# Scaling y in two phases and interleaving its transfers in a masked cosine-softmax kernel

## The chip, the cores and the metric

The kernel runs on the 8 cores of one Trainium2 chip. The metric is the device time of the slowest core in microseconds. Every core has five engines with queues of their own: TensorE (PE: matmul, with its weight loads as PEld), VectorE (DVE), ScalarE (ACT), GpSimd (POOL) and SyncE (SP), which issues the transfers here. Each queue runs in order, and semaphores order the queues against each other.

## The reference

```python
h = jnp.maximum(_layernorm(x, axis=-1), 0.0)          # x: 4096 x 128
cos = _l2norm(h) @ _l2norm(y).T                       # y: 4096 x 128
masked = cos + (1.0 - adj) * NEG                      # adj: 4096 x 4096 of 0 and 1, NEG = -1e10
P = jax.nn.softmax(masked, axis=-1)
x = x + 0.5 * (P @ y) + 0.5 * h
```

## The kernel before

Each core takes 512 rows of x, the matching part of adj (8 MB, transposed), and all of y, which it handles as 32 tiles of 128 rows (tile number t), 4 tiles to a batch. `ADJ_STEPS` = 2 tiles of adj come in one transfer of 512 KB. Floating-point values are split into two f16 halves, high and low, so that the matmuls run in f16.

**Ahead of the loop.** DVE and ACT normalize x and the first tiles of y. PE transposes ("turns") them, ACT casts them to the high half (`xt_hi`, `yt_hi`), and DVE subtracts to get the low half (`xt_lo`, `yt_lo`). For y's own values a scale `y_scale` is needed so that f16 holds them: the largest row norm over all of y. Single squares of tiles 0 to 15 and two 1024-column squares of the late groups (16 to 24 on ACT, 24 to 32 on DVE, L352 and L468) give `bounds_y`; DVE takes the maximum per partition (`ymax_p`) and spreads it on a diagonal (`ymax_diag`), PE sums that over the partitions, DVE takes `ymax_all` (L481), and POOL raises it to the power -0.5 (`y_scale`, L255). With it ACT writes the high half of y's values `v` (L305), and DVE the low half (L406).

**The loop** runs over t. PE computes `score(t + 5)` (three 512-column matmuls into one of five PSUM banks, `SLOTS`; for a tile in `WALL_STEPS` a fourth, the wall, L564), in each fourth step a turn of the batch two ahead (L596), and then the sums of tile t: for each of four row tiles three matmuls (high weights by high values, high by low, low by high) into PSUM (L585 to L588). ACT does exp(t) (L311) and the high weights w_hi(t - 2) (L322), one yt_hi cast and one v high half per batch. DVE does mask(t) (L415), the low weights w_lo(t - 2) (L422), yt_lo (L402) and v's low half (L406) per batch. A mask multiplies exp's result by adj. A tile in `WALL_STEPS` has none: there POOL computes adj - 1 (`absent`, L241), and the wall matmul adds a very negative number before exp.

**What orders it.** All of the order is written out by hand: each queue's code is a loop over t with tables of steps. `score(t)` waits for w_lo(t - 5), whose bank it takes over, the sums of t for w_lo(t) and for the batch's v. POOL runs its own list: the powers (L221), unit vectors of y (L230), absences, and eight folds that add y's batches into `y_fold` for a term at the end (L236). SP issues x in two transfers, y in five (tiles 0 to 4, 4 to 8, and three of 8 tiles), then adj in sixteen, without a wait. At the end PE adds the term `y_total` (L601), and DVE divides and adds the residual.

## Time and profile before

| | |
|---|---|
| median (lowest, highest of 2 runs) | 75.16 us (74.41, 75.92) |
| profiled execution | 74.75 us |
| its span, slowest core (core 5) | 72.9 us |
| spans of all cores | 70.7 to 72.9 us |
| busy on core 5: PE, DVE, ACT, POOL | 59.0, 57.9, 51.2, 44.9 us |
| DMA | 11.10 MB, done by about 39 us |

The span runs from a core's first instruction to its last; the execution's own time lies 1.85 us above that of the slowest core. Times below are microseconds from the span's start. Busy shares are averages over the start, the loop's first part and its last part, which have different limits, so the stretches have to be read apart. A duration in a row includes a tail that the next instruction of the same engine overlaps: the distance between two starts is what an instruction costs its queue.

### The profile page before, as it was taken

How to read it: one execution, taken by the hardware profiler on the slowest of the kernel's cores; microseconds unless marked ns; L12 is line 12 of the kernel's file. 1: busy time of each engine (PE TensorE's matmuls, PEld its weight loads, DVE VectorE, ACT ScalarE, POOL GpSimd, SP SyncE). 2: the span in 40 equal slices, each digit the busy share in tenths (PEclk: the TensorE clock that was granted, in tenths of full speed). 3: DMA queues.
4: the chain of work that ended last, by engine and by line, in shares of the span. 5: the costliest groups of instructions: out<-in, count | busy, mean ns of one | idle time of the engine just before them, and what ended most of it. 6: DMA issues, size and time to landing. Idle time of an engine off the chain costs nothing.

```text
span 72.9 us, 1570 instructions; the slowest of 8 cores (70.7 to 72.9 us)
## 1 busy us (share of the span) xinstructions
PE 59.0 (81%) x549; PEld 39.4 (54%) x549; DVE 57.9 (79%) x122; ACT 51.2 (70%) x119; POOL 44.9 (62%) x58
## 2 busy tenths in 40 slices
PE   0399057966485986999999799999999999999900
PEld 0132034231163654867877586687767677699900
DVE  0390088699499999999999999996996997989460
ACT  6150768987249997498699839959998988983000
POOL 5705082799963574999979999999001999500000
PEclk9999996599999999999999999999999999999999
DMA  0969998999999999999720000000000000000012
GB/s 4 191 130 204 265 321 353 382 389 348 292 328 357 315 321 344 324 368 324 272 90 0 0 0 0 4 0 9 0 0 0 0 0 9 0 0 0 0 56 88
DMA packets 3607, 11.10 MB, mean 152 GB/s; under 512 B 400, under 2 KB 912, under 8 KB 3600
## 3 DMA queue, kind: packets, MB, share of 16 engines
q1 hardware_dynamic: 3600, 11.01, 47.2%
q8 instruction: 4, 0.07, 0.3%
q14 instruction: 3, 0.02, 0.2%
HBM read 10.75 MB, written 0.26 MB: 151 GB/s over the span
## 4 chain that ended last, share of the span: by engine, by line
PE 41%; DVE 19%; POOL 11%; issue 10%; DMA 8%; ACT 5%; SPq 1%; DVEq 0%; POOLq 0%
DMA y_sb<-y 8%; POOL unit_scale_y L221 7%; PE sums L587 6%; PE sums L585 6%; DVE w_lo L422 6%; PE sums L588 6%; PE scores L554 5%; DVE scores L415 5%; PE scores L557 5%; PE scores L560 5%; POOL unit_y L230 4%; PE turned L596 2%; PE scores L564 2%; DVE sumsq_y L397 2%; DVE yt_lo L402 2%
## 5 line engine op out<-in xcount | busy, mean ns | idle before, releaser
L587 PE MATMUL sums<-v,w_hi 128*128 128x128 f16 x128 | 23.5, 222 | 0.0
L585 PE MATMUL sums<-v,w_hi 128*128 128x129 f16 x128 | 23.5, 220 | 0.0
L588 PE MATMUL sums<-v,w_lo 128*128 128x129 f16 x128 | 23.4, 219 | 0.0
L422 DVE SCALAR_TENSOR_TENSOR w_lo<-scores,w_hi 128x512 f16<-128x512 f32 x32 | 21.4, 680 | 1.3 <-ACT w_hi L322 1.1
L311 ACT ACTIVATE scores<-scores 128x512 f32<-128x512 f32 x32 | 18.9, 594 | 1.5 <-PE scores L564 1.0
L322 ACT ACTIVATE w_hi<-scores 128x512 f16<-128x512 f32 x32 | 18.9, 598 | 1.3 <-DVE scores L415 1.3
L554 PE MATMUL scores<-xt_hi,yt_hi 128*128 128x512 f16 x32 | 12.7, 396 | 2.6 <-DVE w_lo L422 2.1
L587 PEld LDWEIGHTS sums<-v,w_hi 128*128 128x128 f16 x128 | 12.5, 97 | 2.6
L585 PEld LDWEIGHTS sums<-v,w_hi 128*128 128x128 f16 x128 | 12.4, 97 | 2.6
L588 PEld LDWEIGHTS sums<-v,w_lo 128*128 128x128 f16 x128 | 12.7, 99 | 0.0
L560 PE MATMUL scores<-xt_hi,yt_lo 128*128 128x512 f16 x32 | 12.6, 395 | 0.0
L557 PE MATMUL scores<-xt_lo,yt_hi 128*128 128x512 f16 x32 | 12.6, 395 | 0.0
L415 DVE TENSOR_TENSOR scores<-scores,adj 128x512 f32<-128x512 f32 x18 | 12.3, 689 | 0.4 <-ACT scores L311 0.2
L241 POOL TENSOR_SCALAR absent<-adj 128x512 bf16<-128x512 f32 x14 | 9.6, 688 | 4.0 <-DMA adj<-adj_t 3.9
L221 POOL TENSOR_TENSOR unit_scale_y<-floored_y,neg_half 128x8 f32<-128x8 f32 (+2 forms) x6 | 8.3, 1385 | 4.7 <-DVE floored_y L392 4.6
L236 POOL TENSOR_TENSOR y_fold<-y_fold,y_sb 128x512 f32<-128x512 f32 x8 | 10.1, 1267 | 0.1
L406 DVE SCALAR_TENSOR_TENSOR v<-y_sb,y_scale,v 128x512 f16<-128x512 f32 (+2 forms) x9 | 8.9, 990 | 1.1 <-ACT v L305 1.1
L230 POOL TENSOR_TENSOR unit_y<-y_sb,unit_scale_y 128x512 f32<-128x512 f32 (+1 forms) x8 | 8.4, 1047 | 0.3
L302 ACT CAST yt_hi<-turned 128x512 f16<-128x512 f32 x7 | 4.1, 585 | 4.7 <-PE turned L596 4.7
L305 ACT ACTIVATE v<-y_sb,y_scale 128x512 f16<-128x512 f32 (+2 forms) x9 | 6.0, 676 | 1.3 <-POOL y_scale L255 1.3
L607 PE MATMUL scores<-warm 128*128 128x512 f16 x10 | 4.4, 626 | 3.0 <-DMA x_sb<-x 3.0
L564 PE MATMUL scores<-absent,wall 128*128 128x512 bf16 x14 | 5.3, 379 | 0.9 <-POOL absent L241 0.9
(79 smaller groups left out, 69.1 us busy)
## 6 DMA issues: line engine op xcount, KB each, us to landing
adj<-adj_t SPq DMA_DIRECT2D x16, 512.0 KB, 17.4
y_sb<-y SPq DMA_DIRECT2D x3, 512.0 KB, 9.9
y_sb<-y SPq DMA_DIRECT2D x2, 256.0 KB, 6.4
x_sb<-x SPq DMA_DIRECT2D x2, 128.0 KB, 2.2
out<-result SPq DMA_DIRECT2D x2, 128.0 KB, 1.7
```

Source lines behind the costliest of these rows:

```text
L221: pool.tensor_tensor(unit_scale_y[:, t0:t1], floored_y[:, t0:t1], neg_half[:, t0:t1], ALU.pow).then_inc(y_scales_done, 1)
L230: pool.tensor_tensor(unit_y[:, b % 2, j0:], y_sb[:, t0:t1, :], unit_scale_y[:, t0:t1].unsqueeze(2).to_broadcast([P, t1 - t0, D]), ALU.mult ...
L311: act.activation(weights_of(t), scores[t % SLOTS][:], ACT.Exp, scale=1.0 / SCALE ** 2).then_inc(exp_ready, 1)
L322: act.activation(w_hi[:, t % W_SLOTS, :], weights_of(t), ACT.Copy, scale=PSCALE).then_inc(hi_ready, 1)
L415: dve.tensor_tensor(weights_of(t), weights_of(t), adj[:, t, :], ALU.mult).then_inc(masked, 1)
L422: dve.scalar_tensor_tensor(w_lo[:, t % W_SLOTS, :], weights_of(t), PSCALE, w_hi[:, t % W_SLOTS, :], ALU.mult, ALU.subtract).then_inc(lo_re ...
L554: pe.matmul(s[:], yt_hi[:, tile], xt_hi[:], start=True, stop=False)
L557: pe.matmul(s[:], yt_hi[:, tile], xt_lo[:], start=False, stop=False)
L560: last = pe.matmul(s[:], yt_lo[:, tile], xt_hi[:], start=False, stop=t not in WALL_STEPS)
L585: pe.matmul(bank[:, o:o + ACC_W], hi, high, start=(t == 0 and j % PER_BANK == 0), stop=False, skip_group_check=True)
L587: pe.matmul(bank[:, o:o + D], hi, low, start=False, stop=False, skip_group_check=True)
L588: return pe.matmul(bank[:, o:o + ACC_W], lo, high, start=False, stop=(t == MT - 1), skip_group_check=True)
```

## The change

- **Transfers.** x comes in one transfer and y's tiles 0 to 7 in one of 4 KB per partition. The other three of y alternate with the first three of adj.
- **Two-phase scale.** The first scale is the bound over tiles 0 to 7 (`SCALE_TILES`), taken as soon as their squares are there, and holds for v of those tiles. The second, over all of y, is computed inside the loop (bound at t = 7, maximum at t = 8) and holds for tiles from 8 on. Between tile 7 and 8 DVE multiplies the sums in PSUM by the ratio of the two (`rescale`, t = 10). ACT now squares both late groups, at t = 4 and 6; the single squares of tiles 8 to 15 move into the loop as well.
- **v's low half** from batch 1 on is made by POOL in two instructions (`v_low`: a scaled copy, then a subtraction), batch 0's stays on DVE.
- **Folds** move from POOL (eight of 4 tiles) to DVE (four reductions over 8 tiles at t = 15, 18, 20, 22).
- **Walls** go from 14 tiles (4, 6, ..., 30) to 12 (14, 16, 17, ..., 31), and are added in a step of their own, 3 tiles ahead; scores run 4 ahead instead of 5, still in five banks.
- **Steps.** Turns, casts and v's high halves follow tables instead of a rule by fours.

```diff
-AHEAD = SLOTS
+AHEAD = SLOTS - 1
...
-Y_CHUNKS = ((0, 4), (4, 8), (8, 16), (16, 24), (24, 32))
+Y_CHUNKS = ((0, 8), (8, 16), (16, 24), (24, 32))
...
+SCALE_TILES = 8
...
-FLOOR_GROUPS = ((0, 4), (4, 8), (8, 16)) + LATE_GROUPS
-SCALE_GROUPS = ((0, 2), (2, 4), (4, 8), (8, 16)) + LATE_GROUPS
+FLOOR_GROUPS = ((0, 4), (4, 8), (8, 12), (12, 16)) + LATE_GROUPS
+SCALE_GROUPS = ((0, 2), (2, 4), (4, 8), (8, 12), (12, 16)) + LATE_GROUPS
...
-WALL_STEPS = (4, 6, 8, 10, 12, 14, 16, 18, 20, 22, 24, 26, 28, 30)
-WALLS_AHEAD = 4
+WALL_TILES = (14, 16, 17, 19, 20, 22, 23, 25, 26, 28, 29, 31)
...
-LATE_STEPS = (5, 11)
-FLOOR_STEPS = (6, 12)
-DEV_STEPS = (22, 23)
-SCALE_STEPS = (8, 14)
-FOLD_STEPS = (10, 12, 15, 18, 20, 23, 25, 27)
+TURN_STEPS = {2: 2, 6: 3, 9: 4, 13: 5, 17: 6, 21: 7}
+CAST_STEPS = {5: 2, 9: 3, 12: 4, 16: 5, 20: 6, 24: 7}
+V_STEPS = {3: 1, 8: 2, 11: 3, 15: 4, 19: 5, 23: 6, 27: 7}
+DEV_STEPS = {15: 1, 22: 2, 23: 3}
+VAR_STEP = 24
+FOLDS = 4
+FOLD_STEPS = (15, 18, 20, 22)
...
-            for i in range(2):
-                tiles = slice(i * NT // 2, (i + 1) * NT // 2)
-                sp.dma_start(x_sb[:, tiles, :], x[:, tiles, :]).then_inc(x_landed[i], 16)
-            for i, (t0, t1) in enumerate(Y_CHUNKS):
+            def load_y(i):
+                t0, t1 = Y_CHUNKS[i]
                 sp.dma_start(y_sb[:, t0:t1, :], y[:, t0:t1, :]).then_inc(y_landed[i], 16)
-            for k in range(MT // ADJ_STEPS):
+            sp.dma_start(x_sb[:], x).then_inc(x_landed, 16)
+            load_y(0)
+            load_adj(0)
+            load_y(1)
+            load_adj(1)
+            load_y(2)
+            load_adj(2)
+            load_y(3)
+            for k in range(3, MT // ADJ_STEPS):
                 load_adj(k)
...
+            def scale(i):
+                pool.wait_ge(ymax_done, i + 1)
+                pool.tensor_tensor(y_scale[:, i:i + 1], ymax_all[:], neg_half[:, 0:1], ALU.pow).then_inc(y_scale_done, 1)
+            def v_low(b):
+                pool.wait_ge(v_hi_done, b + 2)
+                if b > 1:
+                    pool.wait_ge(v_low_done, b - 1)
+                pool.tensor_scalar(scaled_y[:], batch(y_sb, b), scale_of(b * BATCH), 0.0, ALU.mult,
+                                   ALU.add).then_inc(scaled_done, 1)
+                pool.wait_ge(scaled_done, b)
+                pool.tensor_tensor(batch(v, b)[:, :, D + 1:VW], scaled_y[:], batch(v, b)[:, :, 0:D],
+                                   ALU.subtract).then_inc(v_low_done, 1)
...
             y_scales(2)
             to_unit(1)
+            scale(0)
             y_scales(3)
             to_unit(2)
...
-            pool.wait_ge(ymax_done, 1)
-            pool.tensor_tensor(y_scale[:], ymax_all[:], neg_half[:, 0:1], ALU.pow).then_inc(y_scale_done, 1)
-            for i in range(WALLS_AHEAD):
-                absences(i)
-            for t in range(1, MT):
-                b = t // BATCH + 2
-                if t % BATCH == 2 and 2 < b < BATCHES:
-                    to_unit(b)
-                if t in WALL_STEPS and WALL_STEPS.index(t) + WALLS_AHEAD < len(WALL_STEPS):
-                    absences(WALL_STEPS.index(t) + WALLS_AHEAD)
-                if t in SCALE_STEPS:
-                    y_scales(SCALE_STEPS.index(t) + 4)
-                if t in FOLD_STEPS:
-                    fold(FOLD_STEPS.index(t))
-                if t == 25:
-                    pool.wait_ge(var_done, 1)
-                    pool.tensor_tensor(half_rstd[:], var4[:], neg_half[:, 0:NT],
-                                       ALU.pow).then_inc(half_rstd_done, 1)
-            half, folds = BATCH, BATCHES + 1
+            v_low(1)
+            y_scales(4)
+            to_unit(3)
+            scale(1)
+            v_low(2)
+            y_scales(5)
+            to_unit(4)
+            v_low(3)
...
+            absences(14)
+            absences(16)
+            to_unit(5)
+            absences(17)
+            y_scales(6)
+            absences(19)
...
-                y_squares(4 + 4 * i, 8 + 4 * i)
-            t0, t1 = LATE_GROUPS[0]
-            act.wait_ge(y_landed[[c0 for c0, _ in Y_CHUNKS].index(t0)], 16)
-            act.activation(squares_y[:, t0:t1, :], y_sb[:, t0:t1, :], ACT.Square, scale=1.0 / SCALE,
-                           accum_out=bounds_y[:, EARLY_TILES:EARLY_TILES + 1]).then_inc(y_group_act, 1)
+                if i == 0:
+                    y_squares(4, 8)
             exp_scores(0)
             exp_scores(1)
...
+            act.wait_ge(y_scale_done, 1)
+            v_hi(0, 1)
+            weights_hi(0)
+            v_hi(1, BATCH)
             y_hi(1)
             exp_scores(2)
-            weights_hi(0)
-            act.wait_ge(y_scale_done, 1)
-            v_hi(0, 1)
-            v_hi(1, BATCH)
+            y_squares(8, 12)
             for t in range(LAG + 1, MT):
                 exp_scores(t)
                 weights_hi(t - LAG)
+                if t == 4:
+                    late_squares(0)
+                if t == 6:
+                    late_squares(1)
+                if t in CAST_STEPS:
+                    y_hi(CAST_STEPS[t])
+                if t in V_STEPS:
+                    if t == 8:
+                        act.wait_ge(y_scale_done, 2)
+                    v_hi(V_STEPS[t] * BATCH, (V_STEPS[t] + 1) * BATCH)
                 if t in DEV_STEPS:
-                    deviations(NT - 2 + DEV_STEPS.index(t))
-                if t % BATCH == 0 and t // BATCH + 1 < BATCHES:
-                    y_hi(t // BATCH + 1)
-                if t % BATCH == 1:
-                    v_hi(t - 1, t - 1 + BATCH)
+                    deviations(DEV_STEPS[t])
...
+            def fold(i):
+                tiles = slice(i * MT // FOLDS, (i + 1) * MT // FOLDS)
+                dve.tensor_reduce(y_fold[:, i, :], y_sb[:, tiles, :].rearrange("p t d -> p d t"), AX.X,
+                                  ALU.add).then_inc(folded, 1)
...
+            def y_bound(cols, step):
...
+            def rescale(i):
...
+                if i == 0:
+                    dve.wait_ge(summed_early, 1)
+                else:
+                    dve.wait_ge(summed, SCALE_TILES)
+                row_sums = sums[i][:, 0:PER_BANK * ACC_W].rearrange("p (j w) -> p j w", w=ACC_W)[:, :, 0:D]
+                dve.tensor_scalar(row_sums, row_sums, scale_ratio[:, 0:1], None, ALU.mult).then_inc(rescaled, 1)
...
-                if i == 0:
-                    y_squares(8, 14)
+            first_lo(0)
             y_floor(1)
-            y_squares(14, 16)
+            y_bound(SCALE_TILES, 0)
+            first_lo(1)
+            y_max(sums[0], 0)
+            mask(0)
+            v_lo(0, 1, 1)
+            weights_lo(0)
+            y_lo(1)
+            mask(1)
+            v_lo(1, BATCH, 2)
+            dve.wait_ge(y_scale_done, 1)
+            dve.reciprocal(y_rscale[:, 0:1], y_scale[:, 0:1]).then_inc(y_rscale_done, 1)
+            mask(2)
             y_floor(2)
...
-            mask(0)
-            dve.wait_ge(ymax_spread, 1)
-            dve.tensor_reduce(ymax_all[:], sums[0][:, 0:P], AX.X, ALU.max).then_inc(ymax_done, 1)
-            y_lo(1)
-            weights_lo(0)
-            v_lo(0, 1, 1)
-            v_lo(1, BATCH, 2)
-            mask(1)
-            mask(2)
-            weights_lo(1)
...
             for t in range(LAG + 1, MT):
                 mask(t)
-                if t - LAG > 1:
-                    weights_lo(t - LAG)
-                if t in LATE_STEPS:
-                    late_sumsq(LATE_STEPS.index(t))
-                if t in FLOOR_STEPS:
-                    dve.wait_ge(y_late_sumsq, FLOOR_STEPS.index(t) + 1)
-                    y_floor(FLOOR_STEPS.index(t) + 3)
-                if t == 24:
+                if t == 8:
+                    y_max(turned, 1)
+                weights_lo(t - LAG)
...
+                if t in CAST_STEPS:
+                    y_lo(CAST_STEPS[t])
+                if t == 4:
+                    y_squares(8, 14)
+                if t == 5:
+                    y_squares(14, 16)
+                    y_floor(3)
+                if t == 7:
+                    dve.wait_ge(y_group_act, 2)
+                    y_bound(EARLY_TILES + len(LATE_GROUPS), 1)
+                if t == 9:
+                    late_sumsq(0)
+                    dve.wait_ge(y_late_sumsq, 1)
+                    y_floor(4)
+                    dve.wait_ge(y_scale_done, 2)
+                    dve.wait_ge(y_rscale_done, 1)
+                    dve.tensor_tensor(scale_ratio[:], y_scale[:, 1:2], y_rscale[:, 0:1], ALU.mult).then_inc(ratio_done, 1)
+                    dve.reciprocal(y_rscale[:, 1:2], y_scale[:, 1:2]).then_inc(y_rscale_done, 1)
+                if t == 10:
+                    dve.wait_ge(ratio_done, 1)
+                    rescale(0)
+                    rescale(1)
+                if t == 11:
+                    dve.wait_ge(y_rscale_done, 2)
+                    dve.tensor_scalar(out_scale[:], y_rscale[:, 1:2], 0.5, None, ALU.mult).then_inc(out_scale_done, 1)
+                if t == 13:
+                    late_sumsq(1)
+                    dve.wait_ge(y_late_sumsq, 2)
+                    y_floor(5)
+                if t in FOLD_STEPS:
+                    fold(FOLD_STEPS.index(t))
+                if t == VAR_STEP:
...
-                b = t // BATCH + 1
-                if t % BATCH == 0 and b < BATCHES:
-                    y_lo(b)
-                if t % BATCH == 1:
-                    v_lo(t - 1, t - 1 + BATCH, t // BATCH + 2)
...
-                if t in WALL_STEPS:
-                    pe.wait_ge(wall_ready, 1)
-                    pe.wait_ge(absent_done, WALL_STEPS.index(t) + 1)
-                    last = pe.matmul(s[:], wall[:], absent[:, WALL_STEPS.index(t), :], start=False, stop=True)
-                last.then_inc(scores_ready, 1)
+                last = pe.matmul(s[:], yt_lo[:, tile], xt_hi[:], start=False, stop=t not in WALL_TILES)
+                if t not in WALL_TILES:
+                    last.then_inc(scores_ready, 1)
...
-                elif t == 1 or t % BATCH == 0:
-                    pe.wait_ge(v_ready, t // BATCH + 2)
+                elif t == 1:
+                    pe.wait_ge(v_ready, 2)
+                elif t % BATCH == 0:
+                    pe.wait_ge(v_low_done, t // BATCH)
...
             pe.wait_ge(x_hi_done, 1)
             score(0)
+            pe.wait_ge(ymax_step, 2)
+            pe.matmul(sums[0][:, 0:P], ones[:], ymax_diag[:], start=True, stop=True).then_inc(ymax_spread, 1)
             score(1)
             turn(1)
             score(2)
-            pe.wait_ge(ymax_step, 2)
-            pe.matmul(sums[0][:, 0:P], ones[:], ymax_diag[:], start=True, stop=True).then_inc(ymax_spread, 1)
             score(3)
-            score(4)
+            pe.wait_ge(wall_ready, 1)
             for t in range(MT):
-                if t + AHEAD < MT:
+                if t + AHEAD - 1 in WALL_TILES:
+                    add_wall(t + AHEAD - 1)
+                if 0 < t < MT - AHEAD:
                     score(t + AHEAD)
-                if t % BATCH == 0 and t // BATCH + 2 < BATCHES:
-                    turn(t // BATCH + 2)
-                if t == 0:
-                    pe.wait_ge(ymax_done, 1)
                 if t < MT - 2:
+                    if t == 0:
+                        pe.wait_ge(ymax_done, 1)
                     values_ready(t)
                     for j in range(NT):
+                        if t == SCALE_TILES and j % PER_BANK == 0:
+                            pe.wait_ge(rescaled, j // PER_BANK + 1)
                         last = add_values(t, j)
+                        if t == SCALE_TILES - 1 and j == PER_BANK - 1:
+                            last.then_inc(summed_early, 1)
                     last.then_inc(summed, 1)
+                if t == 0:
+                    score(AHEAD)
+                if t == 5:
+                    pe.wait_ge(ymax_step, 4)
+                    pe.wait_ge(y_split, 4)
+                    pe.matmul(turned[:, 0:P], ones[:], ymax_diag[:], start=True, stop=True).then_inc(ymax_spread, 1)
+                if t in TURN_STEPS:
+                    if t == 6:
+                        pe.wait_ge(ymax_done, 2)
+                    turn(TURN_STEPS[t])
```

DVE's queue before, from ymax_all (the maximum over partitions of y's bound) to the low half of batch 1; `scores` is the bank of the masked tile, `v` the scaled values:

```order
L481 TENSOR_REDUCE ymax_all<-sums0 128x1
L402 TENSOR_TENSOR yt_lo<-turned,yt_hi 128x512
L422 SCALAR_TENSOR_TENSOR w_lo<-scores0,w_hi 128x512
L406 SCALAR_TENSOR_TENSOR v<-y_sb,y_scale,v 128x128
L406 SCALAR_TENSOR_TENSOR v<-y_sb,y_scale,v 128x3x128
L415 TENSOR_TENSOR scores1<-scores1,adj 128x512
```

And DVE's queue now, from the same instruction on:

```order
L473 TENSOR_REDUCE ymax_all<-sums0 128x1
L490 TENSOR_TENSOR scores0<-scores0,adj 128x512
L455 SCALAR_TENSOR_TENSOR v<-y_sb,y_scale,v 128x128
L497 SCALAR_TENSOR_TENSOR w_lo<-scores0,w_hi 128x512
L451 TENSOR_TENSOR yt_lo<-turned,yt_hi 128x512
L490 TENSOR_TENSOR scores1<-scores1,adj 128x512
L455 SCALAR_TENSOR_TENSOR v<-y_sb,y_scale,v 128x3x128
```

The mask of tile 0 now stands behind ymax_all, and v's low half of tile 0 ahead of w_lo(0). DVE's queue now at t = 8 to 10, where the second maximum, the ratio and the rescale stand (the first row is mask(8)):

```order
L490 TENSOR_TENSOR scores3<-scores3,adj 128x512
L473 TENSOR_REDUCE ymax_all<-turned 128x1
L497 SCALAR_TENSOR_TENSOR w_lo<-scores1,w_hi 128x512
L490 TENSOR_TENSOR scores4<-scores4,adj 128x512
```

Nothing of this stood there before; mask(8) itself is new, since tile 8 had a wall. POOL's queue before, from the unit vectors of batch 1 on:

```order
L230 TENSOR_TENSOR unit_y<-y_sb,unit_scale_y 128x512
L221 TENSOR_TENSOR unit_scale_y<-floored_y,neg_half 128x8
L230 TENSOR_TENSOR unit_y<-y_sb,unit_scale_y 128x512
L255 TENSOR_TENSOR y_scale<-ymax_all,neg_half 128x1
L241 TENSOR_SCALAR absent<-adj 128x512 x5
```

And now, from the same place:

```order
L247 TENSOR_TENSOR unit_y<-y_sb,unit_scale_y 128x512
L259 TENSOR_TENSOR y_scale<-ymax_all,neg_half 128x1
L238 TENSOR_TENSOR unit_scale_y<-floored_y,neg_half 128x4
L247 TENSOR_TENSOR unit_y<-y_sb,unit_scale_y 128x512
L266 TENSOR_SCALAR scaled_y<-y_sb,y_scale 128x512
L269 TENSOR_TENSOR v<-scaled_y,v 128x4x128
```

y_scale moved ahead of the powers and unit vectors of batch 2, and the absences made way for v's low half.

## Rows read from the trace of the kernel before

**Rows 1.** Stretches, core 5: length, busy us (instructions) per engine, PE clock, DMA share, GB/s

```profile
22.00:41.90 19.90, 17.79 (x187) 12.55 (x185) 19.70 (x32) 17.20 (x33) 16.04 (x18) 1.00 0.73 247
41.90:69.50 27.60, 27.56 (x312) 21.21 (x312) 23.75 (x39) 21.29 (x44) 15.42 (x16) 1.00 0.01 1
```

**Rows 2.** Timeline, DVE and PE, core 5: start, duration, engine, line, operation [idle before]

```profile
41.14 0.68 DVE L422 SCALAR_TENSOR_TENSOR w_lo<-scores,w_hi 128x512 f16<-128x512 f32 x1
41.88 0.39 PE L554 MATMUL scores<-xt_hi,yt_hi 128*128 128x512 f16 x1 [0.41 <-DVE w_lo L422]
...
42.53 0.60 PE L596 MATMUL turned<-ident,unit_y 128*128 128x128 f32 x4
42.97 0.22 PE L585 MATMUL sums<-v,w_hi 128*128 128x129 f16 x1
...
43.66 0.38 PE L554 MATMUL scores<-xt_hi,yt_hi 128*128 128x512 f16 x1
```

**Rows 3.** Timeline around the scale of y, core 5

```profile
17.54 0.28 DVE L481 TENSOR_REDUCE ymax_all<-sums 128x1 f32<-128x128 f32 x1
...
18.96 0.55 POOL L255 TENSOR_TENSOR y_scale<-ymax_all,neg_half 128x1 f32<-128x1 f32 x1
...
19.98 0.35 DVE L406 SCALAR_TENSOR_TENSOR v<-y_sb,y_scale,v 128x128 f16<-128x128 f32 x1 [0.96 <-ACT v L305]
```

**Rows 4.** Timeline of the start, core 5

```profile
12.95 0.16 DVE L392 TENSOR_SCALAR floored_y<-bounds_y 128x4 f32<-128x4 f32 x1
...
13.23 0.63 PE L554 MATMUL scores<-xt_hi,yt_hi 128*128 128x512 f16 x1
...
14.27 1.04 POOL L230 TENSOR_TENSOR unit_y<-y_sb,unit_scale_y 128x512 f32<-128x512 f32 x1
```

**Rows 5.** Landings: y's issues on core 5, the page's issues, core 0's ACT timeline

```profile
L192 SPq DMA_DIRECT2D y_sb<-y x5: 422/429/623, 1.6 to 3.5; - x5
...
DMA to landing us min/median/max: 6.1/7.5/10.8
...
y_sb<-y SPq DMA_DIRECT2D x2, 256.0 KB, 6.4
...
10.52 0.31 ACT L296 ACTIVATE squares_y<-y_sb 128x128 f32<-128x128 f32 x1 [0.53 <-DMA y_sb<-y]
```

**Rows 6.** Timeline of DVE in the loop, core 5

```profile
24.56 0.68 DVE L402 TENSOR_TENSOR yt_lo<-turned,yt_hi 128x512 f16<-128x512 f32 x1
25.16 0.69 DVE L415 TENSOR_TENSOR scores<-scores,adj 128x512 f32<-128x512 f32 x1
...
26.36 1.21 DVE L397 TENSOR_REDUCE sumsq_y<-squares_y 128x8 f32<-128x1024 f32 x1
27.48 0.74 DVE L406 SCALAR_TENSOR_TENSOR v<-y_sb,y_scale,v 128x512 f16<-128x512 f32 x1
```

**Rows 7.** Timeline, a low half on DVE beside a fold on POOL

```profile
39.42 1.79 DVE L406 SCALAR_TENSOR_TENSOR v<-y_sb,y_scale,v 128x512 f16<-128x512 f32 x1
...
39.41 1.27 POOL L236 TENSOR_TENSOR y_fold<-y_fold,y_sb 128x512 f32<-128x512 f32 x1
```

**Rows 8.** Timeline of ACT in the loop, core 5

```profile
24.79 0.74 ACT L305 ACTIVATE v<-y_sb,y_scale 128x512 f16<-128x512 f32 x1
25.40 0.62 ACT L311 ACTIVATE scores<-scores 128x512 f32<-128x512 f32 x1
```

**Rows 9.** Timeline, a wall and what follows it on ACT

```profile
59.63 0.38 PE L564 MATMUL scores<-absent,wall 128*128 128x512 bf16 x1
...
60.05 0.58 ACT L311 ACTIVATE scores<-scores 128x512 f32<-128x512 f32 x1 [0.25 <-PE scores L564]
60.54 0.59 ACT L322 ACTIVATE w_hi<-scores 128x512 f16<-128x512 f32 x1
```

**Rows 10.** Timeline, ymax_diag on core 5, then on core 1

```profile
16.74 0.29 DVE L478 TENSOR_SCALAR ymax_diag<-ident,ymax_p 128x128 bf16<-128x128 f32 x1
...
15.27 1.03 DVE L478 TENSOR_SCALAR ymax_diag<-ident,ymax_p 128x128 bf16<-128x128 f32 x1
```

100 lines of the change are left out of this document (60 added, 40 removed).

## The prediction

> **What bounds the kernel now.** I read the profiled execution of the slowest core first by stretches. From 22 to 41.9 us DVE (VectorE) is busy 19.70 of 19.90 us; from 41.9 to 69.5 us it is PE (TensorE), with 27.56 of 27.60 [rows 1]. So there are two stages behind the start: one that DVE's queue paces and one that PE's queue paces. The waits say the same: PE stands before a score's first matmul until DVE's w_lo releases it. The last such wait ends when w_lo of tile 12 is done: DVE starts it at 41.14, PE starts score 17 at 41.88 and hardly waits again [rows 2]. I call that moment the hand-over. What happens before it counts only through the time at which DVE gets through w_lo(12); what happens after it only through PE's remaining work.
>
> Before DVE's stage lies the start. The y maximum needs all 32 tiles of y, so DVE's ymax_all comes at 17.54, POOL (GpSimd) then ends unit_y and makes y_scale at 18.96 [rows 3], and only then can v and the first sums follow. This is what the change goes after.
>
> **Term 1, the early scale: -3.9 us.** The first scale now needs tiles 0 to 7 alone. On DVE the squares of tiles 12 and 13 that stood ahead of floored_y of group 1 (12.95, [rows 4]) are gone; it can run at about 12.1, ymax_p and ymax_diag follow until 12.7. PE's spread matmul stands behind score(0), whose matmuls end where score(1) begins, at 13.23 [rows 4]. So ymax_all comes at about 13.6 rather than 17.54.
>
> **Term 2, y's tiles 0 to 7 in one transfer: +1.0 us.** The smallest time from issue to landing of a y transfer is 6.1 us, and the two of 256 KB have a median of 6.4, so the second took 6.7 [rows 5]. Issued at 1.6 and some 0.4 later, they landed at 7.7 and 8.8. The same 768 KB with x now land as a whole before ACT may square the first tile: +1.0 us on this core. Below: one x issue instead of two sends y 0.4 us earlier, and if that is passed on in full the term is +0.6. Above: on core 0 ACT waits for tiles 4 to 7 until 10.52 [rows 5]; if the slowest core starts there, the term is +2.7. I take +1.0, since the profiled core is the slowest already.
>
> **Term 3, DVE's work from ymax_all to the end of w_lo(12): +2.5 us.** DVE instructions follow each other closer than their durations: 24.56 to 25.16 is 0.60 us for a 512-column one, 26.36 to 27.48 is 1.12 for a late sum of squares [rows 6]. Before, behind ymax_all: 13 w_lo, 8 masks and 4 yt_lo (25 x 0.60 = 15.0), two late sums 2.25, low halves of v 0.3 + 0.65 + 0.65 + 1.45 + 1.7 = 4.75, small ones 0.4: 22.4. The last low half is 1.79 us because it lies beside POOL's fold [rows 7]. After: 14 masks (no tile below 14 has a wall now), 13 w_lo, 4 yt_lo: 31 x 0.60 = 18.6; two late sums 2.25; low halves of batch 0 only, 0.95; four single squares 0.85; second bound and maximum 0.6; scale ratio, reciprocals, floors, out_scale 0.95; two rescales of 256 columns in PSUM 0.75: 24.95. Low halves leaving (-3.8) are outweighed by six masks (+3.6) and the new small work (+2.7). No row shows a rescale: from nothing to 0.6 each (a 512-column instruction). The folds come at t = 15 to 22, past the hand-over, where DVE is busy 23.75 of 27.60 [rows 1]; four at the late sum's 1.12 us, 4.5, less three masks (1.8) and four low halves, fit. If a fold over strided tiles took twice as long, up to 1 us would come through.
>
> **Term 4, DVE's waits in the same span: +2.8 us.** Before there are about 1.3 us of them, 0.96 of it for v's high half [rows 3]. After, walked along the queues:
> - until exp(0): 0.35.
> - for v(0): POOL makes y_scale behind unit_y of batch 1, which ran at 14.27 for 1.04 [rows 4] and can run 0.9 earlier, so until 14.4, the power 0.55 [rows 3] until 14.95; ACT has exp(1) in hand until 15.4 and then v(0), 0.4 by my estimate from the 0.74 of a whole batch [rows 8]. DVE is idle from 14.8 to 15.8: 1.0; for w_hi(0) 0.25; for yt_hi(1), now behind v, 0.4.
> - t = 5: ACT has four squares and a 1024-column one before exp(5): 0.35.
> - t = 9: the second scale. DVE's second ymax_all, POOL's power 0.55 [rows 3], then ACT's v of batch 2 (24.79 to 25.40 is 0.61, [rows 8]), then exp(9) 0.55, and only then mask(9). That is 1.85 with the handshakes, against 0.6 of own work (w_lo(6)): 1.25. Queued behind ACT's wait are exp(9), w_hi(7), yt_hi(3), and DVE waits for all of them.
> - t = 12: y_lo(4), whose turn comes late on PE: 0.5.
>
> Sum 4.1; less 1.3 it is +2.8. Below, ACT's and POOL's order could leave them hidden: 0.
>
> So w_lo(12) is done 3.9 - 1.0 - 2.5 - 2.8, which is 2.4 us, **later** than before.
>
> **Term 5, PE's work behind the hand-over: +0.85 us.** A score is 41.88 to 42.53, 0.65; a turn 0.44; the sums of a tile 42.97 to 43.66, 0.69 [rows 2]; a wall, one 512-column matmul, is a third of a score, 0.21. Scores (15), sums (20) and turns (3) left at that point are the same, but 11 walls are left instead of 7: 4 x 0.21. The two walls fewer in all are saved earlier, where PE waits anyway.
>
> **Term 6, walls now 3 tiles ahead: +0.4 us.** A wall at 59.63 lets exp start at 60.05, w_hi at 60.54 for 0.59 [rows 9], and w_lo behind it takes 0.68 [rows 2]: 2.3 us from wall(t+3) to sums(t+1). PE has wall, score, sums, score in between: 2.2. Where a turn (0.44) lies there, the yt_hi cast on ACT waits for it and holds exp. Three turns and four uncovered walls at 0.05 each and 0.1 to 0.3 for a turn make 0 to 1.2; I take 0.4.
>
> **The transfers** cost nothing else: adj pairs 0 to 2 come earlier in the queue, y's last quarter later, but ACT needs it at t = 6, beyond 20 us. POOL's low halves (0.65 and 1.27 by its neighbours, the latter a fold's duration [rows 7]) have at least 3 us from v's high half to the sums that need them.
>
> **Sum:** -3.9 + 1.0 + 2.5 + 2.8 + 0.85 + 0.4 = +3.65. The profiled execution took 74.75 us, its span 72.9; 74.75 + 3.65 = **78.4 us**. The median shown, 75.16, is 0.4 above that execution, so this is 4.3% above the median.
>
> **A rule weighed.** On core 1 ymax_diag took 1.03 us; on the slowest core it is 0.29 [rows 10]. The Trainium skill (SBUF — State Buffer, Who interferes with whom) says that a DVE instruction with two SBUF inputs, or a tensor_scalar in a 2-port mode, shares a port pair with GpSimd, and whoever comes second blocks for the whole instruction. By that rule the new second ymax_diag and the four squares at t = 4 and 5, beside a POOL that now carries the low halves, would be held.
>
> **Rivals.**
> - *The waits of term 4 stay hidden* (25%): ACT's and POOL's queues run slightly ahead of my walk, as small differences in exp's start would allow. Then 78.4 - 2.8 = 75.6, within 2%. For it: ACT is idle 2.7 of the 19.90 us now [rows 1]. Against: the chain at t = 9 has no slack in it.
> - *Faster: the early start is carried through* (13%). PE is busy 17.79 of 19.90 in DVE's stage [rows 1], so PE and not DVE might pace the new one. It loses its five early walls there, and terms 3 and 4 would vanish: 74.75 - 3.9 + 1.0 + 0.85 = 72.7. It decides from the point where DVE has idle tenths between 20 and 40 us while PE has none, or where terms 3 and 4 together stay below 0.6 us.
> - *Slower still* (12%): DVE held beside POOL as on core 1: 0.75 for the second ymax_diag [rows 10] and 0.75 over four squares, 79.9; or the slowest core's tiles 0 to 7 land as on core 0: 78.4 + 1.7 = 80.1.
> - The forecast itself 50%, with 76.8 to 79.4 as its own range.
>
> **From this the numbers.** 2% is about what a measurement of this kernel can tell from no change. Slower by over 2% is the forecast and the last rival: 0.62; within 2% 0.25; faster 0.13. The range leaves out the fast rival and a little of the top: 74.8 to 80.4.
>
> **What would show it.** Right: y_scale at about 15 to 16 us and first sums at about 18; ACT's v of batch 2 waiting for POOL's y_scale, then DVE waiting for exp(9) for over 1 us; DVE solid up to w_lo(12), done at 43 to 45; PE solid from there for 28 us. Wrong: w_lo(12) done before 41, masks and w_lo not back to back, or PE idle again past 45 us behind w_hi or exp, which would make term 6 the largest.

## The result, and the profile after

| | before | changed |
|---|---|---|
| median (lowest, highest) | 74.85 us (74.14, 75.92; 10 runs) | 86.29 us (84.71, 87.14; 11 runs) |
| profiled execution | 74.75 us | 86.31 us |
| span of the slowest core | 72.9 us (core 5) | 84.3 us (core 1) |

The changed kernel takes 1.143 times as long (95% interval 1.130 to 1.157). The prediction had 78.4 us. Nine of these eleven executions, and the profiled one, ran in a slower state and are not in the ratio, which therefore rests on the other two and lies below 86.29/74.85. Amounts below go by the ratios; one point (1% of before) is 0.75 us. Most of the ratios' intervals reach 1 to 1.8 points to either side, so by an estimate from them a difference of under 2 points between two runs is not clear of the noise.

From the page of the changed kernel, its busy time and the slices of PE, DVE and the granted clock:

```profile
PE 62.5 (74%) x548; PEld 40.0 (47%) x548; DVE 59.3 (70%) x127; ACT 52.2 (62%) x121; POOL 44.2 (52%) x63
...
PE   0096199684795986539987999896299999995930
...
DVE  0092377489999957998099989939996367385470
...
PEclk9999957999999999995799999999956999999999
```

PE has holes in the middle and a clock that falls twice there (1.2 instead of 2.4 GHz for over a slice each time). The two stretches that answer to [rows 1], cut at the end of w_lo(12), core 1 (stretch and length; busy PE, PEld, DVE, ACT, POOL; granted clock, DMA share, GB/s):

```profile
22.00:45.90 23.90, 18.80 (x175) 12.37 (x172) 20.00 (x46) 16.99 (x35) 14.71 (x17) 0.93 0.59 198
45.90:81.00 35.10, 31.24 (x316) 21.81 (x316) 25.91 (x38) 22.15 (x46) 20.43 (x26) 0.95 0.00 1
```

The first stretch ends 4.0 us later than before, and DVE, busy 19.70 of 19.90 us before, is now idle for 3.9 of 23.9. The second, where PE had 0.04 us of idle time, is 7.5 us longer, with PE busy for 3.7 us more and idle for 3.9, at the lower clock for part of it, and DVE idle for 9.2. So no engine bounds it any more; engines wait for each other. The waits of core 1 (engine, line, releaser: us in total, times, longest):

```profile
ACT yt_hi L344 <- PE turned L684: 8.5, 5, 4.8
PE sums L673 <- DVE w_lo L497: 8.3, 10, 2.2
ACT scores L359 <- PE scores L650: 6.3, 7, 2.5
DVE yt_lo L451 <- ACT yt_hi L344: 5.0, 4, 2.2
DVE w_lo L497 <- ACT w_hi L370: 4.5, 7, 1.2
...
PE sums L673 <- DVE sums L482: 2.2, 1, 2.2
```

The same waits in the kernel before, core 5:

```profile
ACT yt_hi L302 <- PE turned L596: 4.7, 6, 1.5
...
DVE w_lo L422 <- ACT w_hi L322: 1.1, 3, 0.6
...
DVE yt_lo L402 <- ACT yt_hi L302: 0.8, 2, 0.6
```

The start came as it should. These rows answer to [rows 3] and [rows 4]:

```profile
12.99 0.17 DVE L441 TENSOR_SCALAR floored_y<-bounds_y 128x4 f32<-128x4 f32 x1
...
14.05 0.29 DVE L473 TENSOR_REDUCE ymax_all<-sums 128x1 f32<-128x128 f32 x1 [0.17 <-PE sums L715]
...
15.32 0.55 POOL L259 TENSOR_TENSOR y_scale<-ymax_all,neg_half 128x1 f32<-128x1 f32 x1
...
16.34 0.35 DVE L455 SCALAR_TENSOR_TENSOR v<-y_sb,y_scale,v 128x128 f16<-128x128 f32 x1 [1.03 <-ACT v L347]
```

ymax_all comes 3.5 us earlier and y_scale 3.6. Then tile 8 (PE, ACT and DVE of core 1, in order of time):

```profile
34.51 0.38 PE L642 MATMUL scores<-xt_hi,yt_lo 128*128 128x512 f16 x1
37.14 0.22 PE L673 MATMUL sums<-v,w_hi 128*128 128x129 f16 x1 [2.25 <-DVE sums L482]
...
38.48 0.63 PE L639 MATMUL scores<-xt_lo,yt_hi 128*128 128x512 f16 x1
...
40.62 0.77 PE L684 MATMUL turned<-ident,unit_y 128*128 128x128 f32 x4
...
41.43 0.59 ACT L344 CAST yt_hi<-turned 128x512 f16<-128x512 f32 x1 [4.80 <-PE turned L684]
...
42.05 0.69 DVE L451 TENSOR_TENSOR yt_lo<-turned,yt_hi 128x512 f16<-128x512 f32 x1 [2.23 <-ACT yt_hi L344]
```

PE stands 2.25 us for the rescaled sums. Behind that, matmuls run at half the clock. turn(4) comes behind the sums of tile 9, and ACT and then DVE stand until it has passed. On three of the eight cores (2, 4 and 6) PE stands as long, but the granted clock is 1.00 from 34 to 42 us, and DVE waits for the same turn a third as long. Core 4:

```profile
40.48 0.69 DVE L451 TENSOR_TENSOR yt_lo<-turned,yt_hi 128x512 f16<-128x512 f32 x1 [0.76 <-ACT yt_hi L344]
```

On the other five the clock is 0.79 over these 8 us, and the wait is 1.92 to 2.23 us. So some 1.5 us of core 1's 2.23 belong to the clock and 0.76 to the place of the turn. A wait and a turn like these come again in the second stretch, with a fold right behind (tiles 17 to 20; DVE, PE, ACT):

```profile
56.78 0.69 DVE L451 TENSOR_TENSOR yt_lo<-turned,yt_hi 128x512 f16<-128x512 f32 x1 [1.06 <-ACT yt_hi L344]
57.39 1.90 DVE L461 TENSOR_REDUCE y_fold<-y_sb 128x128 f32<-128x1024 f32 x1
59.20 0.69 DVE L490 TENSOR_TENSOR scores<-scores,adj 128x512 f32<-128x512 f32 x1
...
60.54 0.23 PE L673 MATMUL sums<-v,w_hi 128*128 128x129 f16 x1 [2.22 <-DVE w_lo L497]
...
61.69 0.58 ACT L359 ACTIVATE scores<-scores 128x512 f32<-128x512 f32 x1 [2.52 <-PE scores L650]
```

DVE waits 1.06 us for the turn, folds for 1.90, masks, and only then makes the w_lo on which PE stands; the wall behind those sums holds ACT's exp for 2.52 us.

### The profile page after: what moved, and what is told of

Same layout as the page of the kernel before. It is cut to its first block, busy times and chain, and to the rows that moved or that the text cites. A ratio compares the mean times of both kernels' runs of the same rounds, so it can differ in the third digit from the quotient of the medians.

```text
span 84.3 us, 1575 instructions; the slowest of 8 cores (80.5 to 84.3 us)
## 1 busy us (share of the span) xinstructions
PE 62.5 (74%) x548; PEld 40.0 (47%) x548; DVE 59.3 (70%) x127; ACT 52.2 (62%) x121; POOL 44.2 (52%) x63
## 4 chain that ended last, share of the span: by engine, by line
PE 33%; issue 18%; DVE 17%; POOL 11%; DMA 9%; ACT 7%; DVEq 1%; SPq 0%; POOLq 0%; ACTq 0%
DMA y_sb<-y 9%; PE sums L673 6%; DVE w_lo L497 6%; PE sums L675 5%; PE sums L676 5%; POOL unit_y L247 4%; POOL unit_scale_y L238 4%; PE scores L636 3%; PE scores L639 3%; PE scores L642 3%; DVE scores L490 3%; DVE sumsq_y L446 3%; PE turned L684 2%; PE scores L650 2%; DVE y_fold L461 2%
## 5 line engine op out<-in xcount | busy, mean ns | idle before, releaser
L673 PE MATMUL sums<-v,w_hi 128*128 128x129 f16 x128 | 24.9, 228 | 10.8 <-DVE w_lo L497 8.3
L675 PE MATMUL sums<-v,w_hi 128*128 128x128 f16 x128 | 24.8, 229 | 0.0
L676 PE MATMUL sums<-v,w_lo 128*128 128x129 f16 x128 | 24.8, 226 | 0.0
L490 DVE TENSOR_TENSOR scores<-scores,adj 128x512 f32<-128x512 f32 x20 | 13.8, 692 | 2.4 <-ACT scores L359 2.4
L238 POOL TENSOR_TENSOR unit_scale_y<-floored_y,neg_half 128x4 f32<-128x4 f32 (+2 forms) x7 | 7.7, 1103 | 13.8 <-DVE floored_y L441 13.8
L266 POOL TENSOR_SCALAR scaled_y<-y_sb,y_scale 128x512 f32<-128x512 f32 x7 | 4.8, 692 | 9.6 <-ACT v L347 9.6
L451 DVE TENSOR_TENSOR yt_lo<-turned,yt_hi 128x512 f16<-128x512 f32 x7 | 4.8, 688 | 5.0 <-ACT yt_hi L344 5.0
L269 POOL TENSOR_TENSOR v<-scaled_y,v 128x512 f16<-128x512 f32 x7 | 8.0, 1143 | 0.6
L461 DVE TENSOR_REDUCE y_fold<-y_sb 128x128 f32<-128x1024 f32 x4 | 7.7, 1918 | 0.0
L254 POOL TENSOR_SCALAR absent<-adj 128x512 bf16<-128x512 f32 x12 | 7.3, 617 | 0.0
## 6 DMA issues: line engine op xcount, KB each, us to landing
y_sb<-y SPq DMA_DIRECT2D x4, 512.0 KB, 10.6
```

The lines of the kernel that those rows point to most:

```text
L238: pool.tensor_tensor(unit_scale_y[:, t0:t1], floored_y[:, t0:t1], neg_half[:, t0:t1], ALU.pow).then_inc(y_scales_done, 1)
L490: dve.tensor_tensor(weights_of(t), weights_of(t), adj[:, t, :], ALU.mult).then_inc(masked, 1)
L673: pe.matmul(bank[:, o:o + ACC_W], hi, high, start=(t == 0 and j % PER_BANK == 0), stop=False, skip_group_check=True)
L675: pe.matmul(bank[:, o:o + D], hi, low, start=False, stop=False, skip_group_check=True)
L676: return pe.matmul(bank[:, o:o + ACC_W], lo, high, start=False, stop=(t == MT - 1), skip_group_check=True)
```

## The experiments

### The folds

Theory A: the four folds on DVE are a main cause. Edit of the changed kernel:

```diff
-                if t in FOLD_STEPS:                  # DVE, 4 reductions over 8 tiles
-                    fold(FOLD_STEPS.index(t))
+            fold(1)                                  # POOL, 7 additions of 4 tiles
+            fold(2)
...
```

> The changed kernel with its four folds of y taken off DVE and put back on POOL (seven additions of a batch in POOL's idle places). Theory A: the second half is long because DVE's folds take 1.9 us each, twice the 1.1 us of the late sum of squares by which I priced them, and one of them delays w_lo(19), makes PE wait 2.2 us and lets its clock fall. It expects 7.7 us less on DVE, no 2.2 us wait at t = 19, and 82 to 83 us instead of 86.3. Theory B: the walls added 3 tiles ahead couple the queues and would still cost the time: 85.5 to 86.3. If the folds hold only the one wait, 84.

Measured: 82.24 us, ratio 1.104 (1.093 to 1.115), 3.9 points less. That is theory A's number. The reverse, the change's folds put into the kernel before:

> The kernel before with y's folds as four strided reductions on VectorE at steps 15, 18, 20 and 22, as in the change, in place of its eight additions on GpSimd. If the folds' price of some 1.9 us each is not hidden in the second stage by any slack (theory A): 78 to 79.5 us, as much as they cost the changed kernel. If the changed kernel only pays so much since its walls stand late and its ring of scores is one shorter, and the kernel before hides them as the prediction said of 1.1 us folds: 74.7 to 76 us.

Measured: 77.91 us, ratio 1.042 (1.026 to 1.058). DVE of that run, core 0, from its second fold to its third:

```profile
45.70 1.92 DVE L421 TENSOR_REDUCE y_fold<-y_sb 128x128 f32<-128x1024 f32 x1
47.54 0.68 DVE L408 TENSOR_TENSOR scores<-scores,adj 128x512 f32<-128x512 f32 x1
48.13 1.27 DVE L415 SCALAR_TENSOR_TENSOR w_lo<-scores,w_hi 128x512 f16<-128x512 f32 x2
49.33 0.68 DVE L395 TENSOR_TENSOR yt_lo<-turned,yt_hi 128x512 f16<-128x512 f32 x1
49.93 1.92 DVE L421 TENSOR_REDUCE y_fold<-y_sb 128x128 f32<-128x1024 f32 x1
```

No wait stands in these rows: here DVE itself is the bound. Before, it was busy 23.75 of 27.60 us [rows 1]; with four folds at 1.84 (45.70 to 47.54) it would be 31.1, 3.5 more than 27.6, and 3.1 are measured. In the changed kernel DVE has 9.2 us of idle time in that stretch, and yet folds cost 2.9 us (3.9 points). So DVE's time alone does not explain the price there, and next the length was changed:

```diff
-FOLD_STEPS = (15, 18, 20, 22)
+FOLD_STEPS = (15, 15, 18, 18, 20, 20, 22)
...
-                dve.tensor_reduce(y_fold[:, i, :], y_sb[:, tiles, :].rearrange("p t d -> p d t"), AX.X,
+                dve.tensor_tensor(y_fold[:], first, batch(y_sb, b), ALU.add).then_inc(folded, 1)
```

> The changed kernel with the folds still on VectorE at steps 15, 18, 20 and 22, as seven contiguous additions of four tiles (two, two, two and one) in place of four strided reductions of 1.9 us. By the masks, which are of the same shape, an addition takes 0.69 us: 1.3 us for two. If it is the length of each stop that costs: 1.3 in place of 1.9 us and 0.7 at the last, so 3.0 us less on VectorE, and the time falls by 1.5 to 3 us, to 83.3 to 84.8 us. If a stop of any length costs as much, since it delays the next w_lo by a place in the order: 85.5 to 86.3 us. If the prediction's size was the only fault (folds of 1.1 us are hidden): near 82.3 us.

Measured: 85.89 us, ratio 1.154 (1.138 to 1.170): no gain. But the four stops together were only some 1.0 us shorter (6.3 instead of 7.3), where 3.0 were expected. DVE and POOL of core 7 at step 15:

```profile
46.48 1.14 DVE L462 TENSOR_TENSOR y_fold<-y_sb 128x512 f32<-128x512 f32 x1
47.66 1.06 DVE L462 TENSOR_TENSOR y_fold<-y_fold,y_sb 128x512 f32<-128x512 f32 x1
...
47.07 1.12 POOL L266 TENSOR_SCALAR scaled_y<-y_sb,y_scale 128x512 f32<-128x512 f32 x1
```

Two additions took 2.2 us here, each beside POOL's work. The assumed 0.69 each was wrong, so this run doesn't decide between length and place.

### The walls

```diff
-                if t not in WALL_TILES:
-                    last.then_inc(scores_ready, 1)
+                if t in WALL_TILES:
+                    last = pe.matmul(s[:], wall[:], absent[:, i, :], start=False, stop=True)
+                last.then_inc(scores_ready, 1)
...
-                if t + AHEAD - 1 in WALL_TILES:
-                    add_wall(t + AHEAD - 1)
```

> The changed kernel with each wall added together with its score, 4 tiles ahead instead of 3, and POOL's absences one place earlier. Theory B: the wait of exp for a wall (6.3 us on ACT in the changed kernel) goes and with it 2.5 to 4 us: 82.5 to 84. Theory A (folds): the folds still stand ahead of w_lo, the walls give under 1 us: 85.3 to 86.3.

Measured: 85.18 us, ratio 1.138 (1.123 to 1.154): half a point, inside the interval. With the folds edit together:

> The changed kernel with both edits of the earlier runs at once: the folds added on GpSimd again (-4.05 us alone) and each wall added with its score, four tiles ahead (-1.1 us alone). If the two causes are separate the gains add: about 81 us. If the walls are hidden behind the folds' delays, they count more once these are gone: 79 to 80.3 us, and the first square sums wait for w_hi less than the 8.7 us in ten waits that the trace with folds on GpSimd showed. If the walls only moved the wait elsewhere: 82 us, as the folds alone.

Measured: 81.25 us, ratio 1.090 (1.080 to 1.100), 5.3 points below the change and 1.4 below the folds alone, with intervals that overlap. And the look-ahead alone, in the kernel before (`AHEAD = SLOTS - 1`):

> The kernel before with scores four tiles ahead instead of five and nothing else of the change; each wall is still added with its score. If the look-ahead of four tiles costs by itself: 76 to 77.5 us, with waits for w_hi of 0.5 us or more in the second stage. If what costs is that the change adds the wall a further tile behind its score: within 0.4 us of before, 74.8 to 75.2 us.

Measured: 74.92 us, ratio 1.003 (0.998 to 1.008). In that kernel four scores ahead cost nothing that shows; with the change's later walls and turns it wasn't tried.

### The rescale and the clock behind it

> The changed kernel without the rescale of the sums between tile 7 and 8 (this part of the computation is left out), so PE doesn't wait for it before the sums of tile 8. In the changed kernel PE waits 2.25 us there, its clock is halved right behind, turn(4) comes late and DVE waits 2.2 us for it. Theory C, that this wait and the clock behind it cost the first half: 2 to 3 us less, 83.5 to 84.5. If PE only waits for w_lo(8) instead: 0.8 us less, 85.5.

Measured: 83.72 us, ratio 1.124 (1.109 to 1.139), 1.9 points less, at the edge of the noise. PE and the stretch around it on core 6:

```profile
36.47 0.23 PE L671 MATMUL sums<-v,w_hi 128*128 128x129 f16 x1 [1.76 <-DVE w_lo L497]
...
34.00:42.00 8.00, 6.02 (x60) 3.79 (x58) 7.07 (x15) 5.17 (x11) 6.67 (x8) 1.00 0.28 102
```

PE still stands 1.76 us, for w_lo(8), but the clock stays at its upper level there, on all eight cores. Is it the 0.5 us more of waiting or the clock that costs? This run keeps the wait and fills it:

```diff
+                    if t == SCALE_TILES:
+                        pe.wait_ge(y_split, 5)
+                        for _ in range(9):
+                            pe.matmul(turned[:], warm[:, 0:P], warm[:], start=True, stop=True)
```

> The changed kernel with nine idle 512-column matmuls on TensorE ahead of the sums of tile 8, from the landing of v of the fifth tile of the second batch on, so that TensorE is busy while it waits 2.25 us for the rescaled sums. If the clock that fell behind this wait is what made turn(4) late: the granted clock stays at its upper level from 37 to 41 us, the sums of tile 8 take 0.9 instead of 1.1 us and the scores behind 0.22 apart instead of 0.43, turn(4) is done at about 39 instead of 40.6, VectorE's wait for yt_lo falls from 2.23 to about 0.6 us, and the time falls by 1.5 to 2 us, to about 84.5 us. If the wait itself is the cost and not the clock: 86 us or more, with turn(4) as late as before.

Measured: 84.47 us, ratio 1.132 (1.119 to 1.145), 1.1 points less, inside the intervals. The stretch behind the wait, in the changed kernel on core 1 and then in this one on core 5 (columns as above):

```profile
37.20:40.60 3.40, 3.40 (x27) 2.56 (x28) 2.63 (x6) 0.00 (x0) 3.32 (x5) 0.55 0.04 16
```

```profile
36.60:40.60 4.00, 4.00 (x47) 3.04 (x48) 3.24 (x7) 1.20 (x3) 3.92 (x6) 1.00 0.05 14
```

The clock stayed at its upper level, here and on all eight cores. turn(4) was done at 39.4 instead of 41.4, which is 1.5 us less behind the first sums of tile 8 (36.57 and 37.14), and DVE's wait for it was 0.76 instead of 2.23. By the traces, then, most of the rescale's price was the clock; the measured times agree, but their intervals overlap. With folds on POOL, each wall with its score and no rescale:

> The changed kernel with folds on GpSimd, each wall with its score, and no rescale (left out, so the sums of tiles 0 to 7 keep the first scale). If the three causes add (-5.0 for the first two, -2.6 for the rescale): 78.4 to 79 us, and what is left against before is some 4 us from the start, the exp waits and the transfers. If the rescale's cost lies partly under that of folds and walls: 79.5 to 81 us. If the rest is small: below 77.5 us.

Measured: 79.88 us, ratio 1.072 (1.061 to 1.083): 7.1 points, and 3.9 + 1.4 + 1.9 are 7.2. They add, within the noise.

### The transfers

The change's transfers in the kernel before, whole and then without the interleaving:

> The kernel before with the transfers of the change alone (x in one, y's tiles 0 to 7 in one, y alternating with adj). My prediction priced the late start of the first squares at +1.0 us. The y maximum also needs the last quarter of y, which now lands behind three adj transfers (1 MB to 1.5 MB later, some 2.5 to 3 us). Theory: 76 to 78 us, by +1.0 to +3.0. Rival: the start is hidden, 74.5 to 75.5.

> The kernel before with x in one transfer and y's tiles 0 to 7 in one, and all of y ahead of the adjacency as before: the change's transfers without the interleaving. All of the change's transfers cost 2.5 us in this kernel. If the merged first transfers are what costs (term T2 of the prediction, 1.0 us for y and 0 for x): 75.8 to 77.3 us. If it is the interleaving, since this kernel's one scale needs all 32 tiles of y before the first sums: at most 75.2 us here, and the 2.5 us came with the later y tiles.

Measured: 77.26 us, ratio 1.037 (1.027 to 1.047), and 75.11 us, 1.008 (1.003 to 1.012). The merged first transfers cost 0.6 us (0.2 to 0.9), the interleaving 2.2, since one scale over all of y has to wait for the last quarter. Core 0 of the first run:

```profile
DVE squares_y L475 <- DMA y_sb<-y: 3.9, 1, 3.9
...
PE sums L637 <- DVE ymax_diag L485: 3.1, 1, 3.1
```

In the changed kernel, with the old transfers:

> The changed kernel with the transfers of before: x in two, y's tiles 0 to 3 and 4 to 7 apart, the adjacency behind all of y. In the kernel before the new transfers alone cost 2.5 us. If they cost the changed kernel the same through the start (VectorE waits for y's first tiles): 83.8 to 85 us. If two-phase scales hide most of it, since only tiles 0 to 7 are needed for the first scale: 85.3 to 86.3 us. If the old order delays the adjacency that the first values need: above 86.5 us.

Measured: 87.43 us, ratio 1.164 (1.152 to 1.177), 2.1 points more, with intervals that overlap. The number lies where the third reading had it, above 86.5. The first sums started at 17.5 us on core 0, no earlier to speak of than the changed kernel's 17.8, and DVE waited 3.2 us for adj. So in the changed kernel the new transfers are no part of the loss; the interleaving wasn't taken back by itself there.

### The turns

By now 7 points had no cause. Among the longest waits of the first section are those for yt_hi and yt_lo behind a turn. In the kernel before, turn(b) stands behind score(4b-3) and ahead of the sums of tile 4b-8, so it needs w_lo(4b-8), whose bank that score takes over; in the change it stands behind the sums of tile 4b-7 (for b from 4 on), which need w_lo(4b-7). The cast on ACT and yt_lo on DVE stayed at step 4b-4 (DVE's stands right behind w_lo(4b-6)). Theory D: that leaves DVE one w_lo and one mask of its own to do while w_lo(4b-7) goes round through sums, turn and cast, where before it had two of each.

```diff
-TURN_STEPS = {2: 2, 6: 3, 9: 4, 13: 5, 17: 6, 21: 7}
+TURN_STEPS = {2: 2, 6: 3, 8: 4, 12: 5, 16: 6, 20: 7}
```

> The changed kernel with the turns of batches 4 to 7 one step earlier on TensorE: behind the sums of tiles 8, 12, 16 and 20 in place of 9, 13, 17 and 21. In the change VectorE meets yt_lo of a batch right behind the w_lo that the turn's own sums wait for, so it stands while sums, turn and cast go round (5.0 us in four waits, 2.23, 1.06, 1.46 us among them). If this round trip is a cause of its own (theory D): the waits fall to under 0.5 us each and the time by 1.5 to 3 us, to 83.3 to 84.8 us. If the wait only moves to the next w_lo, since scores and walls are as late as before: at most 0.5 us less, 85.8 to 86.3 us.

Measured: 82.73 us, ratio 1.115 (1.104 to 1.127), 2.8 points less. Its waits on core 4, against 8.5 and 5.0 us above:

```profile
ACT yt_hi L344 <- PE turned L684: 3.0, 2, 2.8
...
DVE yt_lo L451 <- ACT yt_hi L344: 0.6, 2, 0.3
```

And the reverse, in the kernel before and with nothing else: the turns behind the sums of tile 4b-7, as in the change. (Batch 3, which the change turns and casts a step later still, moves here too, with its cast in place; so five turns move and not four.)

```diff
-                if t % BATCH == 0 and t // BATCH + 2 < BATCHES:
-                    turn(t // BATCH + 2)
...
                     last.then_inc(summed, 1)
+                if t % BATCH == 1 and 2 < (t + 7) // BATCH < BATCHES:
+                    turn((t + 7) // BATCH)
```

> The kernel before with its turns of batches 3 to 7 where the change has them: behind the sums of tile 4b-7 in place of ahead of those of tile 4b-8, the rest of it as it was. If the round trip from w_lo over sums, turn and cast to yt_lo costs by itself (theory D): VectorE's wait for yt_hi rises from 0.8 us in two waits to 1 us or more in each, and the time by 1.5 to 4 us, to 76.2 to 78.7 us. If five scores ahead and early walls absorb it: 74.5 to 75.2 us.

Measured: 82.07 us, ratio 1.108 (1.097 to 1.120). One moved call costs 10.8 points (8.1 us), more than any other part did in either kernel. Its waits on core 3, and one of five such places on DVE (on core 4, the slowest, the two waits are 15.1 and 10.6 us):

```profile
ACT yt_hi L302 <- PE turned L596: 13.5, 7, 3.4
...
DVE yt_lo L402 <- ACT yt_hi L302: 9.8, 5, 2.4
```

```profile
28.54 1.27 DVE L422 SCALAR_TENSOR_TENSOR w_lo<-scores,w_hi 128x512 f16<-128x512 f32 x2
32.10 0.69 DVE L402 TENSOR_TENSOR yt_lo<-turned,yt_hi 128x512 f16<-128x512 f32 x1 [2.28 <-ACT yt_hi L302]
```

DVE's wait rose by 9.0 us (from 0.8), and 8.1 reached the end, so little was absorbed. Two of the five places lie ahead of w_lo(12), in the stage that DVE paced; that the other three weren't absorbed either, where PE had been the bound, is measured but not taken apart. Both reverse edits together:

> The kernel before with both: folds as four strided reductions on VectorE (+3.2 us alone) and the late turns of batches 3 to 7. If the two only add, the sum of their single prices: 77.9 us plus what the late turns cost alone. If a fold right behind the wait for yt_lo costs more than in a row of VectorE without waits (theory E, the changed kernel's 2.2 us gap at its third fold): 1 us or more above that sum. If VectorE waits in the late turns while it would otherwise fold: below the sum.

Measured: 86.92 us, ratio 1.171 (1.153 to 1.189): as slow as the change. The single prices add to 15.0 points, measured are 17.1; that is on theory E's side, but within the intervals. Prices do not carry over from one kernel to the other: these two edits cost the kernel before more than the whole change costs it, and taking them back in the changed kernel gives back much less, as the next run shows.

### What the mends leave

> The changed kernel with two mends alone: folds on GpSimd (-4.05 us alone) and the turns of batches 4 to 7 one step earlier (-3.6 us alone). If the two are separate they add: about 78.6 us. If they share a cost, since a fold is dear only where the late turn has already used up TensorE's lead (theory E, by which folds and late turns together cost the kernel before 1.7 us more than the sum of each alone): 79.5 to 81 us, and walls and idle matmuls then add at most 1 us to reach the 79.15 us of all mends.

Measured: 81.44 us, ratio 1.084 (1.076 to 1.092): 5.9 points, and singly 3.9 + 2.8 = 6.7, so here the two share little, if anything. (The expectation counted from medians and not from ratios.)

> The changed kernel with all mends at once: folds on GpSimd, each wall with its score, nine idle matmuls while TensorE waits for the rescaled sums, and the turns of batches 4 to 7 one step earlier. Folds and walls together measured 81.25 us. If the clock (-1.8 us alone) and the turns (up to -2) add to that: 77.5 to 79 us, still slower than before. If the early turn already cures what the busy clock cured, since both act on yt_lo: 78.5 to 80 us. If the early start of the two-phase scale pays once nothing gives it back: below 74.7 us, the kernel before.

Measured: 79.15 us, ratio 1.068 (1.058 to 1.077): 7.5 points, where singly they are 9.2. No version here beats the kernel before. Core 1, from 40 us on:

```profile
40.00:73.50 33.50, 32.79 (x364) 24.45 (x361) 23.62 (x39) 26.57 (x54) 28.25 (x33) 1.00 0.01 2
```

PE is nearly solid from 40 us. The ends of w_lo(12) and of PE's last sums:

```profile
44.11 0.68 DVE L506 SCALAR_TENSOR_TENSOR w_lo<-scores,w_hi 128x512 f16<-128x512 f32 x1
...
73.45 0.22 PE L680 MATMUL sums<-v,w_lo 128*128 128x129 f16 x1
```

So w_lo(12) is done at 44.8 us, 3.0 later than before, and PE's last sums come 28.9 us behind it, 1.2 more than before. The prediction had 2.4 and 1.25 for these two. With the mends the kernel comes near to what was forecast for the change.

> The changed kernel with folds on GpSimd, each wall with its score, the turns one step earlier, and no rescale (left out, so the sums of tiles 0 to 7 keep the first scale); no idle matmuls. With the idle matmuls and the rescale this was 79.15 us, and TensorE was busy 32.8 of the 33.5 us behind 40 us there, so what is left must lie ahead of 40 us. If the rescale is the larger part of it: 76 to 77.5 us. If it is in the order of VectorE's work around tile 8 and the second scale, and the rescale itself is cheap once its clock drop is gone: 78 to 79 us.

Measured: 80.72 us, ratio 1.076 (1.068 to 1.083), so neither number. PE of core 7 around tile 8, and a stretch behind it:

```profile
36.89 0.23 PE L675 MATMUL sums<-v,w_hi 128*128 128x129 f16 x1 [1.85 <-DVE w_lo L506]
...
38.87 0.33 PE L686 MATMUL turned<-ident,unit_y 128*128 128x128 f32 x1 [1.11 <-POOL unit_y L247]
...
40.70:45.00 4.30, 4.30 (x40) 3.10 (x38) 3.34 (x6) 2.42 (x5) 4.19 (x6) 0.75 0.02 4
```

With no rescale PE still waits 1.85 us instead of 2.25, now for w_lo(8), which stands on DVE behind the late sum of squares and the second scale's small work; and the earlier turn(4) meets POOL's unit_y. So most of the stop at tile 8 belongs to the order of DVE's work, and the rescale is what stood last in it. But this run also gave up the idle matmuls. The mean granted clock between 22 and 45 us is 0.85 to 0.93 on six of its eight cores, where it is 1.00 on all eight with the idle matmuls (79.15 us). Its time therefore has two causes in it, and doesn't price the rescale alone.

## Why the prediction went wrong

The direction held, the size didn't: +3.65 us predicted, +10.7 by the ratio, +11.6 between the profiled executions. By the ratio the miss is 7.1 us. By the trace it is some 8, of which 1.6 lie ahead of the hand-over and 6.2 behind it. The steps that failed are the folds at the end of term 3, the late turns in terms 4 and 6, and a clock drop that no term had.

- **Terms 1 and 2** held. Together they put ymax_all 2.9 us earlier, and 3.5 are measured. y_scale started at 15.32, in the 15 to 16 that were named, and v(0) followed a wait of 1.03 where 1.0 was predicted. The merged transfers cost the kernel before 0.6 us in a run of their own, where +1.0 was used.
- **The transfers "cost nothing else"** held for this kernel: taking them back gained nothing.
- **Term 3** had DVE's work up to w_lo(12) some 0.7 us too low (DVE's busy time there rose by 3.2 us, from 22.96 to 26.18, against +2.5), the rescale about right: 0.87 us for two against 0.75. It failed in its last sentences. Four folds were priced at the late sum's 1.12 us and said to fit; a strided one takes 1.92, so 7.7 us in place of 4.5. The step's own escape, "if a fold took twice as long, up to 1 us would come through", was too low: 3.1 us in the kernel before, 2.9 in the changed one. That is the largest single part of the miss that a run in the changed kernel shows.
- **Term 4** held at t = 9: v of batch 2 waited 1.9 us for y_scale and DVE 1.3 for exp(9). It failed at "t = 12: y_lo(4), whose turn comes late on PE: 0.5". Measured is 2.23. The place of the turn was nearly right, 0.76 on the cores whose clock stayed up; the other 1.5 are the clock behind PE's stand of 2.25 us, and neither the stand nor the clock was in any term. All of DVE's waits up to w_lo(12) rose by 4.3 us against +2.8. With 0.7 more of work and a start that was 0.6 better, that makes the 1.6 us by which w_lo(12) came later than predicted (45.86, not 44.2).
- **Term 5** counted PE's work right: 316 matmuls behind the hand-over against 312 [rows 1] are the four walls. PE's busy time there, 31.24 us, is 2.8 above 27.6 + 0.85; part of that is the lower clock (0.95 on the mean), the rest wasn't taken apart.
- **Term 6** had "0.1 to 0.3 for a turn" and 0.4 in all. Turning four batches one step earlier in the changed kernel gave back 2.8 points (2.1 us), part of it at term 4's t = 12; five turns put late in the kernel before cost 8.1 us. The prediction looked at how far ahead the *walls* are and took the turns as an extra load on PE. It didn't ask which w_lo each turn now stands behind, nor that ACT's cast and DVE's yt_lo hold everything queued behind them. The walls' own step measured half a point alone and 1.4 beside the folds edit, both inside the intervals, so the 0.4 us given for them is neither confirmed nor refuted.
- **The last line of the prediction** named the sign for this: PE idle again past 45 us. It is what the trace shows: behind 45.9 us PE waits 3.9 us for w_lo, ACT 6.3 for walls, DVE 4.5 for w_hi. But it stood there as a way to be wrong, with no price and no rival behind it.
- **The rivals.** The faster one and the hidden waits fell; "slower still" had the right side, at 80.1 us at most. **The rule weighed** (the Trainium skill, SBUF — State Buffer, Who interferes with whom) was borne out at one of the places named, for 0.3 us in all:

```profile
22.76 0.61 DVE L429 CUSTOM_DVE_ANT_0 squares_y<-y_sb 128x128 f32<-128x128 f32 x1
...
23.31 0.28 DVE L429 CUSTOM_DVE_ANT_0 squares_y<-y_sb 128x128 f32<-128x128 f32 x1
```

The first square, with two SBUF inputs and beside POOL's scaled copy, took 0.61 us where the next, which started just ahead of POOL's next instruction, took 0.28. The second ymax_diag was not held (0.29), but POOL was idle then (28.47 to 30.21), as it was beside the last two squares, so these don't test the rule. The additions of 1.14 and 1.06 us in the folds' experiment agree with it.

What stays open: 6.8 points are left with all mends. The forecast's own +3.65 us is 4.9 points, so the mends account for most of the miss, and some 2 points of it have no cause of their own. Most of what is left arises ahead of the hand-over, in spite of first sums that start 3.4 us earlier than before (18.19 and 21.54); part of it is the order of DVE's work at tile 8 (the last experiment). How much the six new masks, the waits for exp and the second scale take of it wasn't tried one by one. Nor is it known why late turns and folds cost the kernel before 17.1 points and give back 5.9 in the changed one.

## What to carry to other kernels

When a diff moves an instruction that is the middle of a chain over several engines (here DVE, PE, ACT, DVE), write down for each link which tile's result it stands behind, before and after, and count what the last engine can do in between. Here the price hung on that count and not on the instruction's own length. A table that replaces a rule by fours is such a move, even where the work is the same. Ask of each new wait of TensorE what the clock does behind it. And price an access pattern only from a row with that pattern: as long as no row has it, twice the nearest one belongs in the sum's range, on the engine that is nearest to its limit. Last, what a part costs when it is put into one kernel is not what another gives back when it is taken out.

## What was new about the hardware

A reduction over 1024 columns read with a stride, to 128 results, took 1.92 us on DVE; one over contiguous columns, to 8 results, took 1.21 [rows 6]. Stride and number of results differ at once, so which of them costs isn't shown. PE's clock fell to its lower level behind a stand of 2.25 us and stayed there for some 3.4 us on core 1, but not on three other cores that stood as long; with 2.1 us of idle matmuls in that gap it stayed up on all eight, and the kernel was some 0.8 us faster for doing more, a gain inside the intervals. And a POOL copy of 0.69 us took 1.12 beside DVE additions that took 1.14 and 1.06 in place of 0.69: both engines were held.
